# The cross stage of a decoder layer: GpSimd's three row operations go to VectorE, routing takes fewer steps, and attention's opening is reordered

## The diff under test

In the cross stage VectorE now computes `h_fw`, adds the bias into `res` (as the step for `i - 2`) and adds `h_n` into `res`; GpSimd keeps the row tags, a new sum `r_seen` of the masks, and the indirect DMAs. The router's bias is added by a product into PSUM, and ScalarE copies the logits out. The places come from three products into one PSUM region (rows before, rows of earlier sequences, the regions' bases) in place of sums on VectorE. The softmax sum of the four chosen comes from ScalarE's accumulation, ScalarE negates the maximum, and one operation weighs the masks. VectorE's drains are shared between the routing steps and the gate steps. In attention's opening the loads are put in another order with a semaphore each, several memsets go to GpSimd and constants are prepared in later rounds, `wqk` is split in two pieces, and TensorE begins with 14 products on ones and zeros and has six more in round 1. `FILLERS` stays 6.

```diff
-            sp.dma_start(cst[:], consts).then_inc(ld_cst.sem, 16)
 
             def load_x(p, u):
                 sp.dma_start(res[:, bass.ds(2 * p, 2), :], x_v[:, bass.ds(2 * p, 2), :]).then_inc(ld_x[u].sem, 16)
 
             load_x(0, 0)
+            sp.dma_start(wqk[:], w_qk_t.rearrange("(c p) n -> p c n", p=P)).then_inc(ld_wa[0].sem, 16)
+            sp.dma_start(ident, consts[:, C_ID:C_ID + P]).then_inc(ld_id.sem, 16)
             load_x(1, 1)
-            sp.dma_start(wqk[:], w_qk_t.rearrange("(c p) n -> p c n", p=P)).then_inc(ld_wa.sem, 16)
-            sp.dma_start(wv[:], w_v_t.rearrange("(c p) n -> p c n", p=P)).then_inc(ld_wa.sem, 16)
-            sp.dma_start(wo[:], w_o_t.rearrange("(c p) n -> p c n", p=P)).then_inc(ld_wa.sem, 16)
+            sp.dma_start(wv[:], w_v_t.rearrange("(c p) n -> p c n", p=P)).then_inc(ld_wa[1].sem, 16)
+            sp.dma_start(cst[:, P:C_END], consts[:, P:C_END]).then_inc(ld_cst.sem, 16)
+            sp.dma_start(wo[:], w_o_t.rearrange("(c p) n -> p c n", p=P)).then_inc(ld_wa[2].sem, 16)
...
+                if isinstance(i, int) and i == 2:
+                    pool.memset(c_x[:], 0.0).then_inc(cleared.sem, 1)
+                if isinstance(i, int) and i == 3:
+                    pool.memset(pay[:], 0.0).then_inc(cleared.sem, 1)
+                    pool.memset(pad[:], 0.0).then_inc(cleared.sem, 1)
+                if isinstance(i, int) and i == 4:
+                    for k in range(4):
+                        pool.memset(b2_r[k][:].bitcast(F32), 0.0).then_inc(cleared.sem, 1)
+                    pool.memset(gw_t[:], 0.0).then_inc(cleared.sem, 1)
...
             def cross(i, w, on, half_, quarter_):
-                v = (w + 1) % 2
-                if on(3):
-                    pool.wait_ge(rsqrt.sem, rsqrt.at(i))
-                    if has(i - 4):
-                        pool.wait_ge(h_scale.sem, h_scale.at(i - 4))
-                    pool.tensor_tensor(h_fw[:].rearrange("p (h d) -> p h d", d=X_DH),
-                                       n_rstd[:, 2:].rearrange("p (h a) -> p h a", a=1)
-                                       .to_broadcast([P, X_HEADS, X_DH]),
-                                       gnw[:].rearrange("p (h d) -> p h d", d=X_DH), ALU.mult
-                                       ).then_inc(h_factor.sem, 1)
                 if on(5):
-                    if isinstance(i, int) and i >= SEQS:
-                        pool.wait_ge(scatter[(w + 3) % 4].sem, scatter[(w + 3) % 4].at(quarter_(5) - 1))
-                    pool.tensor_tensor(pay[:, (w + 3) % 4, C_ROW:C_ROW + 1].bitcast(I32), rows_id[:, bass.ds(i - 5, 1)],
+                    slot = (w + 3) % 4
+                    pool.wait_ge(ln3_x.sem, ln3_x.at(i - 5))
+                    pool.tensor_tensor(h_tick[0:1, w:w + 1], half[0:1, 0:1], half[0:1, 0:1], ALU.add)
+                    pool.tensor_tensor(pay[:, slot, C_ROW:C_ROW + 1].bitcast(I32), rows_id[:, bass.ds(i - 5, 1)],
                                        zero_id[:], ALU.add).then_inc(tagged.sem, 1)
-                if on(1):
-                    pool.wait_ge(ln2_q.sem, ln2_q.at(i - 1))
-                    pool.tensor_tensor(seq(i - 1), seq(i - 1), gnb[:], ALU.add).then_inc(bias_in.sem, 1)
-                if on(3):
-                    pool.wait_ge(bias_in.sem, bias_in.at(i - 3))
-                    if has(i - 8):
-                        pool.wait_ge(scatter[w].sem, scatter[w].at(quarter_(8)))
-                    pool.wait_ge(h_scale.sem, h_scale.at(i - 3))
-                    pool.tensor_tensor(h_tick[0:1, w:w + 1], half[0:1, 0:1], half[0:1, 0:1], ALU.add)
-                    pool.tensor_tensor(seq(i - 3), seq(i - 3), h_n[:], ALU.add).then_inc(h_out.sem, 1)
-                if on(5):
+                    pool.wait_ge(place.sem, place.at(i - 5))
+                    pool.tensor_tensor(r_seen[:], r_seen[:], r_maskb[:], ALU.add).then_inc(seen.sem, 1)
                     pool.wait_ge(tagged.sem, tagged.at(i - 5))
                     pool.wait_ge(dest.sem, dest.at(i - 5))
                     pool.tensor_tensor(x_tick[0:1, bass.ds(i - 5, 1)], half[0:1, 0:1], half[0:1, 0:1], ALU.add)
                     for k in range(TOP_K):
-                        pool.indirect_dma_start(routed, bass.IndirectOffsetOnAxis(ap=r_dst[:, (w + 3) % 4, k:k + 1], axis=0),
-                                                pay[:, (w + 3) % 4, :], None).then_inc(scatter[(w + 3) % 4].sem, 16)
+                        pool.indirect_dma_start(routed, bass.IndirectOffsetOnAxis(ap=r_dst[:, slot, k:k + 1], axis=0),
+                                                pay[:, slot, :], None).then_inc(scatter[slot].sem, 16)
...
+            dve.memset(ones_bf[:], 1.0).then_inc(warm.sem, 1)
+            dve.memset(fill_bf[:], 0.0).then_inc(warm.sem, 1)
             dve.memset(x_am[:], 0.0).then_inc(setup.sem, 1)
             dve.memset(x_hl[:].bitcast(F32), 0.0).then_inc(setup.sem, 1)
             dve.memset(v_c[:], 1.0 / TAU).then_inc(setup.sem, 1)
-            dve.memset(c_x[:], 0.0).then_inc(setup.sem, 1)
-            dve.memset(pay[:], 0.0)
-            dve.memset(pad[:], 0.0)
-            dve.memset(ones_bf[:], 1.0)
-            dve.memset(fill_bf[:], 0.0)
...
+            def constants(i):
+
+                if i == 3:
+                    for row in (0, 32):
+                        dve.tensor_copy(ones_r[row:row + 1, :], t_ones[row:row + 1, 0:1].to_broadcast([1, P]))
+                    dve.tensor_copy(ident_r[:], ident)
...
+                if isinstance(i, int) and i == 1:
+                    for c in range(CH):
+                        dve.wait_ge(wa_hi.sem, wa_hi.at(0, c + 1))
+                        dve.tensor_tensor(wqk_lo[:, c], wqk[:, c], wqk_hi[:, c].bitcast(F32), ALU.subtract
+                                          ).then_inc(wa_lo.sem, 1)
+                    low_x()
+                    stats()
+                    dve.wait_ge(wa_hi.sem, wa_hi.at(0, 3))
+                    dve.tensor_tensor(wv_lo[:], wv[:], wv_hi[:].bitcast(F32), ALU.subtract).then_inc(wa_lo.sem, 1)
...
+                dve.wait_ge(counted.sem, counted.at(0))
+                dve.tensor_copy(t_cnt[:], ps_pos)
+                dve.tensor_tensor(t_end[:], ps_pos, cst[:, C_BASE:C_BASE + EXPERTS], ALU.add)
...
-                if on(5):
-                    dve.wait_ge(logits.sem, logits.at(i - 5))
-                    if has(i - 6):
-                        dve.wait_ge(rexp.sem, rexp.at(i - 6))
-                    dve.tensor_tensor(r_lg[:], ps_lg, rbias[:], ALU.add).then_inc(logits_b.sem, 1)
                 if on(2):
                     if has(i - 3):
                         dve.wait_ge(heads.sem, heads.at(i - 3))
                     dve.wait_ge(scores.sem, scores.at(i - 2, 1))
                     dve.wait_ge(decay.sem, decay.at(i - 2, 1))
                     dve.tensor_tensor(x_c[:, 0:4], ps_s[:, 0:4], x_d[:, 0:4], ALU.mult).then_inc(weigh.sem, 1)
+                    dve.wait_ge(ln2_q.sem, ln2_q.at(i - 2))
+                    if on(5):
+                        dve.wait_ge(logits_b.sem, logits_b.at(i - 5))
+                        if has(i - 6):
+                            dve.wait_ge(rexp.sem, rexp.at(i - 6))
+                    dve.tensor_tensor(seq(i - 2), seq(i - 2), gnb[:], ALU.add)
+                elif on(5):
+                    dve.wait_ge(logits_b.sem, logits_b.at(i - 5))
+                    dve.wait_ge(rexp.sem, rexp.at(i - 6))
+                    dve.drain()
                 if on(5):
-                    dve.drain()
                     dve.max(r_top[:], r_lg[:])
                     dve.drain()
-                    dve.tensor_scalar(r_neg[:], r_top[:, 0:1], -1.0, None, ALU.mult)
                     dve.max_index(r_idx[:], r_top[:], r_lg[:]).then_inc(pick4.sem, 1)
-                    dve.drain()
-                    dve.tensor_tensor(r_hot[:], iota16.rearrange("p (a e) -> p a e", a=1).to_broadcast(
-                        [P, TOP_K, EXPERTS]), r_idx[:, 0:TOP_K].rearrange("p (k a) -> p k a", a=1).to_broadcast(
-                        [P, TOP_K, EXPERTS]), ALU.is_equal)
-                    dve.drain()
-                    with nc.allow_low_precision(reason="zeros and ones"):
-                        dve.tensor_reduce(r_maskb[:], r_hot[:].rearrange("p k e -> p e k"), AX.X, ALU.add
-                                          ).then_inc(masks.sem, 1)
                 if on(2):
                     dve.wait_ge(scores.sem, scores.at(i - 2))
                     dve.wait_ge(decay.sem, decay.at(i - 2))
                     dve.tensor_tensor(x_c[:, 4:8], ps_s[:, 4:8], x_d[:, 4:8], ALU.mult).then_inc(weigh.sem, 1)
+                dve.drain()
+                if on(5):
+                    dve.tensor_tensor(r_hot[:], iota16.rearrange("p (a e) -> p a e", a=1).to_broadcast(
+                        [P, TOP_K, EXPERTS]), r_idx[:, 0:TOP_K].rearrange("p (k a) -> p k a", a=1).to_broadcast(
+                        [P, TOP_K, EXPERTS]), ALU.is_equal)
                 if on(1):
```

(166 more changed lines are left out.)

2 lines of the change are left out of this document (removed).

## The program it belongs to

```python
# x: (32, 128, 256), ctx: (32, 128, 256)
x = x + attention(layernorm(x), Wq, Wk, Wv, Wo)                 # 16 heads
x = x + cross(layernorm(x), ctx, ctx, Wi, Wf, gn_w, gn_b)       # 8 heads
x = x + experts(layernorm(x), router, w1, b1, w2, b2)           # 16 experts, top 4

def cross(q, k, v, ...):
    gates = concat(q, k, v) @ W.T + b            # itilde, ftilde
    csum = cumsum(log_sigmoid(ftilde))
    D = exp(csum_i - csum_j + itilde_j - max)    # causal
    C = (q @ k.T) * D / tau
    H = (C @ v) / (max(|sum C|, exp(-max)) + 1e-6)
    return normalise_per_head(H) * gn_w + gn_b

def experts(h, ...):
    probs = softmax(h @ router_w + router_b); topw, topi = top_k(probs, 4)
    topw = topw / sum(topw)
    return sum_k topw[k] * (gelu(h @ w1[e_k] + b1[e_k]) @ w2[e_k] + b2[e_k])
```

## Baseline

| | before |
|---|---|
| median of 3 runs | 1050.45 us (1044.7 to 1051.39) |
| the profiled execution | 1041.77 us, span 1039.7 us |
| TensorE busy | 919.9 us (88%) |
| VectorE busy | 690.4 us (66%) |
| ScalarE busy | 579.4 us (56%) |
| GpSimd busy | 486.9 us (47%) |
| cross stage, 260 to 440 us (180 us): TensorE, VectorE, ScalarE, GpSimd busy | 167.94, 154.92, 103.56, 112.16 us |

### Its profile

One profiled execution on the slowest core, in us unless ns is written; L12 is line 12 of the kernel. 1 busy time (PEld: TensorE's weight loads), 2 busy tenths in 40 slices (PEclk: granted clock), 3 DMA queues, 4 the chain that ended last, 5 costly groups with the idle time before them and its releaser, 6 DMA issues.

```text
span 1039.7 us, 26667 instructions
## 1 busy us (share of the span) xinstructions
PE 919.9 (88%) x7093; PEld 860.7 (83%) x7125; DVE 690.4 (66%) x2156; ACT 579.4 (56%) x1595; POOL 486.9 (47%) x649
## 2 busy tenths in 40 slices
PE   3999979999999999997177879998999999899995
PEld 3999968888787878786076879997999999799995
DVE  6777746888888888887426565555556565465553
ACT  2555536655555555554154556665666675465663
POOL 1111101366565656565613445554555655545555
PEclk9999989999999999997578999999999999999998
DMA  6400001142222222221445665565556574555554
GB/s 199 118 0 0 1 11 50 61 133 100 91 98 91 98 91 98 91 98 68 142 139 139 136 158 86 87 137 117 92 103 124 102 176 82 98 126 86 92 88 54
DMA packets 114594, 100.36 MB, mean 97 GB/s; under 512 B 31136, under 2 KB 105904, under 8 KB 114544
## 3 DMA queue, kind: packets, MB, share of 16 engines
q0 software_dynamic: 26976, 38.03, 19.8%
q1 hardware_dynamic: 76340, 47.07, 16.5%
q10 hardware_dynamic: 11228, 14.70, 4.3%
HBM read 52.82 MB, written 46.92 MB: 96 GB/s over the span
## 4 chain that ended last, share of the span: by engine, by line
PE 38%; DVE 23%; DMA 13%; issue 11%; DVEq 5%; POOL 3%; ACT 3%; ACTq 1%; SPq 1%; POOLq 1%
PE psum L1197 27%; DMA out_rows<-e_y,e_idx 12%; DVE x_m L880 2%; DVE x_am L861 2%; DVE e_y L932 2%; PE psum L1378 2%; PE psum L1319 2%; PE psum L1259 1%; DVE x_ncs L845 1%; DVE w_parts L753 1%; DMA xt_rows<-routed_rows 1%; PE psum L1207 1%; PE psum L1343 1%; DVE x_c L842 1%; DVE x_c L824 1%
## 5 line engine op out<-in xcount | busy, mean ns | idle before, releaser
L1197 PE MATMUL psum<-e_xh,w_parts 128*128 (+1 forms) x1152 | 246.6, 287 | 26.7 <-DVE e_xl L918 19.3
L617 POOL DMA_INDIRECT out_rows<-e_y,e_idx x144 | 236.8, 1644 | 58.9 <-issue 54.7
L1197 PEld LDWEIGHTS psum<-e_xh,w_parts 128*128 128x128 f32 x1152 | 196.6, 194 | 30.0 <-issue 30.0
L1197 PE MATMUL psum<-w_parts,e_hh 128*128 128x256 f32 x1152 | 219.1, 286 | 2.2 <-DVE e_hl L924 2.2
L1135 ACT ACTIVATE e_h<-psum,e_b 128x256 f32<-128x256 f32 x288 | 132.9, 475 | 130.4 <-PE psum L1197 119.5
L1197 PEld LDWEIGHTS psum<-w_parts,e_hh 128*128 128x128 f32 x1152 | 176.8, 189 | 3.5 <-DVE e_hl L924 3.4
L1197 PE MATMUL psum<-e_xl,w_parts 128*128 (+1 forms) x576 | 164.3, 285 | 0.0
L1197 PE MATMUL psum<-w_parts,e_hl 128*128 128x256 f32 x576 | 161.2, 280 | 0.0
L604 POOL DMA_INDIRECT routed_rows<-pay,r_dst x128 | 124.8, 975 | 46.3 <-issue 46.0
L918 DVE TENSOR_TENSOR e_xl<-psum,e_xh 128x512 f32 (+1 forms) x73 | 50.5, 691 | 139.2 <-ACT e_xh L1128 139.2
L616 POOL TENSOR_TENSOR tick<-half 1x1 f32 (+1 forms) x144 | 44.1, 307 | 197.9 <-DVE e_y L932 168.5
(11 more groups left out here) (190 smaller groups left out, 1933.0 us busy)
## 6 DMA issues: line engine op xcount, KB each, us to landing
xt_rows<-routed_rows SPq DMA_DIRECT2D x73, 256.0 KB
w_in<-w ACTq DMA_DIRECT2D x28, 512.0 KB
routed_rows<-pad SPq DMA_DIRECT2D x16, 288.0 KB
res<-x SPq DMA_DIRECT2D x16, 256.0 KB, 2.8
c_t<-ctx_t SPq DMA_DIRECT2D x32, 128.0 KB, 2.1
c_x<-ctx_t SPq DMA_DIRECT2D x128, 32.0 KB
out_rows<-res SPq DMA_DIRECT2D x32, 128.0 KB
xt_meta<-routed_rows SPq DMA_DIRECT2D x73, 32.0 KB
```

The source lines that it names most:

```text
L617: pool.indirect_dma_start(out, bass.IndirectOffsetOnAxis(ap=e_idx[k][:], axis=0), e_y[k][:], None, compute_op=ALU.add).then_inc(added[k].s ...
L1197: mm = pe.matmul(out_, a, b, start=(first and n == 0), stop=(last and n == len(todo) - 1))
```

## Forecast, written ahead of the run

The prediction took VectorE to bind cross rounds at 10.4 us, then TensorE at 9.5, and attention to be TensorE-bound: 1050 less 29 (cross stage) less 8 (opening) is 1013 us; predicted 1014 us, range 1000 to 1035.

## Measured

The kernel now needs 2.6% less time.

The kernel after takes 1020.88 us (median of four, 1019.15 to 1022.25) against 1048.49 us before (1044.7 to 1051.39); the ratio is 0.974, 95% interval 0.970 to 0.978. The profiled executions took 1020.36 us after (span 1018.6 us) and 1041.77 us before (span 1039.7 us). Ratios and their intervals are of the fast executions alone; medians and ranges take in all.

The account below looks back on a forecast made before the run.

Parts of the forecast that it names:

- The opening: Attention's opening: first projection starts near 10 us instead of 16.88, 7 us; warm-up products may save 2 us more.
- The sum: Whole kernel: 1050 - 29 (cross stage) - 8 (opening) = 1013 us, experts stage unchanged.
- VectorE's relief: Cross stage: 1.1 us of relief and 0.4 from grouped drains; VectorE's round falls to about 8.7 us.
- TensorE's round of 9.5 us: Cross stage: TensorE then binds at 9.5 us a round instead of 10.4, gaining 0.9 us, 29 us over 32 rounds.
- one round's wait of 0.83 us: Cross stage: TensorE's wait for `r_lg`, 0.83 us, taken off the 10.4 us round to give 9.6.
- smaller gaps: Cross stage: smaller gaps in TensorE's round, about 0.3 us, also taken off.
- new products: Cross stage: two small products add 0.2 us to TensorE's round.
- The fillers: Cross stage: six filler products counted within TensorE's round, in which it waits 0.83 us for `r_lg`.
- The other side: Cross stage: waits inside VectorE's order add 1.5 us a round, 1060 us; chance of slower by over 1% 0.03.
- The forecast way to lose: Cross stage: waits in VectorE's order, holding `h_fw`, `h_n` and the add into `seq`, each with a serial drain behind.
- its main term: Cross stage: 0.9 us a round gained, over 32 full rounds 29 us.

## Review

### Why the time was in the range and the cross stage gave a quarter of what was forecast

**The main cause of the measured 2.6%.** The gain has two parts of similar size. Attention's opening alone gives 10 to 12 us: with it and the old cross stage the kernel took 1033.6 us. The rest of the change gives 12 to 17 us more, to 1020.9 us, of which the traces show 7.8 us in the cross stage itself and 4.8 us in the handover to the experts. It is no larger because the new cross stage runs against TensorE's queue, 10.15 us a round, in which the six products on zeros a round (the fillers) were kept: without them the kernel takes 992.3 us.

**The opening, forecast at 7 us for the earlier start and perhaps 2 for warmer products.** Right. The first projection starts 8.0 us earlier (8.89 instead of 16.88 us). Its twelve 128x512 products then start 0.23 us apart instead of 0.43, which is 2.2 us more, and the cross stage begins 10.5 us earlier. The sum took only 8 of the 9 us. That the products put ahead of the first projection are what shortens the spacing is argued, as no run leaves them out alone. The granted clock of the profile reads 1.00 in this stretch in both kernels, so its column does not show the lower level; the spacing does, 512 columns in 0.43 us being 1.2 GHz. On the spacing the Trainium skill's page "TensorE: Matmul & The Clock Gate" (part 1, "Wait — 56ns, not 53.3ns?") has 426.7 ns at N = 512 for the cold array and 215.7 for the warm one: the trace agrees with both, within 0.02 us.

**VectorE's relief, forecast at 1.7 us a round, to 8.7 us.** Right in kind. VectorE's busy time fell from 8.9 to 7.8 us a round. Without fillers the round is 9.12 us where TensorE and VectorE share the chain, so 8.7 was not reached. The three operations cost 0.42 us each, not 0.3 to 0.4. The relief from GpSimd's operations was real: `x_m` fell from 843 to 281 ns and the scan of `x_am` from 841 to 414. But part of it comes from the order, not from the move. With the three operations put back on GpSimd and the new order kept, both stayed short and other operations stretched instead; 0.92 us a round of stretch came back for 1.26 us of work taken off. The trace agrees with the Trainium skill's page "SBUF — State Buffer" ("Who interferes with whom"): a VectorE instruction with two SBUF inputs contends with a GpSimd instruction that reads SBUF. The stretched ones, `x_hl`, `x_ncs` and `n_mr`, have two such inputs. The sum of bias and scan into `x_am`, with one of its large inputs in PSUM, took 0.34 us beside a GpSimd addition that started with it, as it does without one. `h_n` tells nothing here: it takes 425 ns in both kernels, and from 340 to 355 us, in the trace before and in that with the operations back on GpSimd, no large operation of GpSimd runs beside it.

**The step that failed: TensorE's round of 9.5 us.** The prediction took one round's wait of 0.83 us and 0.3 us of smaller gaps off 10.4 us, added 0.2 for new products, and so had 0.9 us a round to gain, 29 us in all. The measured round is 10.15 us, from 10.34: the cross stage gained 7.8 us. Two terms were mis-sized. The first is the gaps. Two rounds of the kernel before in which TensorE did not wait took 9.70 us each, so there were 0.64 us to win from 10.34, and not 1.1. The wait for `r_lg` changes from round to round, 9.1 us in all in 180 us; the smaller gap that the profile shows ahead of the fillers, 2.9 us in 180, is a product whose record is missing. The second is the new products. TensorE's queue grew by 0.45 us, from 9.70 to 10.15, and not by 0.2: the bias product puts 0.22 us into it, and the stretch from the first place product to the product on `x_m` went from 1.12 to 1.33 us. With these sizes the prediction's own sum gives 10.34 - 0.64 + 0.43, or 10.13 us.

**The fillers, which the prediction counted and did not question.** They were worth having before. There VectorE bound at 10.34 us, TensorE had idle time, and without them the granted clock fell, to 0.71 on average from 280 to 320 us; the kernel took 1070.7 us, about 25 us more. After the change TensorE has no idle time: without them the clock stays at 1.00 in the middle of the stage, and 28.6 us are gained. With three of them the kernel takes 1003.5 us. One of the four executions without any took 1008.4 us, at a mean granted clock of 0.943 against 0.956 to 0.961, so there the clock can still fall.

**The handover, not in the prediction.** It fell from 36.4 to 31.7 us. In the last rounds GpSimd's queue of indirect DMAs is the chain, and before the change `h_fw` and the addition of `h_n` stood in the same queue; VectorE's `h_n` waited 5.2 us for `h_fw` there. With these operations back on GpSimd and the rest of the change kept, the handover is 36.0 us and the kernel 1028.4 us. So moving them bought nearly nothing in the round while TensorE's queue set it (10.18 against 10.15 us), and 4.3 us at the end of the stage. Without fillers the move counts in the round too: 9.12 us against 9.81, and 992.3 us against 1021 at the least.

**The other side.** The forecast way to lose, longer waits in VectorE's order, did not occur: VectorE is busy 30.7 of 40 us after, 34.7 before, and waits 1.4 us a round for ScalarE. The gain was 27.6 us by the medians where the sum had 37: 21 us too much was expected of the cross rounds and the experts took 2.0 us more, against 2.5 us more in attention, 4.8 in the handover, and medians that moved 6.5 us more than the spans of the two profiled executions. So the total came nearer than its main term did, by parts that were not forecast.

### What to carry to other kernels

When one engine is relieved, ask how long the queue of the next one is: take it from rounds in which that engine did not wait, if the trace has any (here 9.70 us), and not from one round less its longest wait. Ahead of a gap count the weight loads against the products, since a missing record looks like idle time. Products that only keep the clock up must be tried again after every change that shortens another engine's round: they are free while TensorE waits, and cost their full length once it does not. Operations on GpSimd beside a full VectorE are not free for it; moving them pays in the round only where TensorE's queue does not set it, and may pay where GpSimd's own queue ends a stage.

### What the runs showed of the hardware

The same edit, six products on zeros left out, took 28.6 us off one kernel and added about 25 us to the other. In the kernel that became slower, TensorE was busy 33.8 of 40 us at clock 1.00 from 400 to 440 us, and earlier had stretches at a mean of 0.71; in the one that became faster, it was busy 39.9 of 40 us and the clock did not move in the middle of the stage. Also, an 8x128 or 40x128 operation of two SBUF inputs on VectorE takes 0.28 us by itself and 0.84 us beside a 128x256 addition on GpSimd, which itself takes 0.72 us: the small operation becomes longer by most of the large one's length. One of 8x128 with an input in PSUM took 0.34 us beside such an addition and without it.
